# Reordering the first eight attention slots of a cross-attention and ternary feed-forward kernel

### Which function is being tuned?

```python
def xattn(query, key, value, mask, Wq, bq, Wk, bk, Wv, bv, Wo, bo):
    q = heads(query @ Wq + bq) / scale
    k = heads(key @ Wk + bk)
    v = heads(value @ Wv + bv)
    scores = jnp.einsum('bhqd,bhkd->bhqk', q, k)
    scores = jnp.where(mask[:, None, None, :] == 0, NEG_INF, scores)
    attn = jax.nn.softmax(scores, axis=-1)
    ctx = jnp.einsum('bhqk,bhkd->bhqd', attn, v)
    return ctx.transpose(0, 2, 1, 3).reshape(B, Qlen, HDIM) @ Wo + bo

def weight_quant(w):
    scale = 1.0 / jnp.clip(jnp.mean(jnp.abs(w)), 1e-05)
    return jnp.clip(jnp.round(w * scale), -1.0, 1.0) / scale

def ffn(x, w_gate, w_up, w_down):      # bitlinear: act_quant(x) @ weight_quant(w).T
    return bitlinear(jax.nn.silu(bitlinear(x, w_gate)) * bitlinear(x, w_up), w_down)

x = x + xattn(layernorm(x), ctx, ctx, mask, ...)
out = x + ffn(layernorm(x), ...)
```

### What does the change do?

- SP loads the mask to four partitions (the first of each head's 32) instead of 128; GpSimd clears the rest beforehand.
- In slots 0 to 4 TensorE turns x and runs the next slot's Q projection in a new order: x tile 4 is turned in slot 0 behind the Q projection and no longer ahead of it, x tile 5 likewise and into another bank (PV).
- GpSimd normalizes tile 6 behind the first spread; in slots 0 to 4 the norm of tile s+7 comes ahead of the low part of attention, and the low parts of Wo are made in slots 2 to 4.
- ScalarE starts the sums of absolute weights behind slot 0's exponentials and K, no longer ahead of them. VectorE's norms of tiles 4 to 7 move behind Q's low part.
- The sum of weights of slot 7 goes to bank DEN, behind the Q projection, instead of PJ ahead of x's turn.
- At the seam GpSimd makes the low part of attention of slot 30 at the head of slot 31's duties.

```diff
--- before.py
+++ after.py
@@ -307,7 +307,7 @@
         spread_out, res_out, rstd2_step, s_gu_out = (
             sem("spread_out"), sem("res_out"), sem("rstd2_step"), sem("s_gu_out"))
 
-        IDENT_DONE, POOL_SETUP = 10, 16
+        IDENT_DONE, POOL_SETUP = 10, 17
 
         block = stack.enter_context(nc.Block())
 
@@ -405,7 +405,10 @@
             load_wk(1)
             load_wv(1)
             load_wq(1)
-            sp.dma_start(neg_in[:].rearrange("p b n -> p (b n)"), mask_row.broadcast_to([P, B * SK])).then_inc(mask_in, 16)
+            sp.wait_ge(setup_pool, IDENT_DONE + 1)
+            for hl in range(HG):
+                row = slice(hl * DH, hl * DH + 1)
+                sp.dma_start(neg_in[row].rearrange("p b n -> p (b n)"), mask_row).then_inc(mask_in, 16)
             load_x(4)
             load_x(5)
             load_wq(2)
@@ -596,40 +599,50 @@
                                     pattern=[[-1, P]], channel_multiplier=1).then_inc(setup_pool, 1)
             pool.wait_ge(setup_pool, 9)
             nc.gpsimd.tensor_copy(ident16[:], ident[:]).then_inc(setup_pool, 1)
+            nc.gpsimd.memset(neg_in[:], 0).then_inc(setup_pool, 1)
             nc.gpsimd.memset(w_sums[:], 0.0).then_inc(setup_pool, 1)
             nc.gpsimd.memset(k_hi[:, :, SK:P].bitcast(F32), 0.0).then_inc(setup_pool, 1)
             nc.gpsimd.memset(k_lo[:, :, SK:P].bitcast(F32), 0.0).then_inc(setup_pool, 1)
             nc.gpsimd.memset(ones_row[:].bitcast(F32), 1.0).then_inc(setup_pool, 1)
             nc.gpsimd.memset(mask_rows[:, :, SK:P].bitcast(F32), 2 * NEG).then_inc(setup_pool, 1)
-            assert IDENT_DONE + 6 == POOL_SETUP
+            assert IDENT_DONE + 7 == POOL_SETUP
             rstd1_of(0)
             rstd1_of(1)
             pool.wait_ge(bias_in, 32)
             nc.gpsimd.tensor_scalar(bq_sb[:], bq_sb[:], DH ** -0.5, 0.0, ALU.mult, ALU.add).then_inc(setup_pool, 1)
             rstd1_of(2)
             rstd1_of(3)
-            for n in (4, 5, 6):
+            for n in (4, 5):
                 rstd1_of(n)
                 norm1_apply(n)
 
             def slot(s):
                 spread_max(s)
-                if 1 <= s < 5:
+                if s == 0:
+                    rstd1_of(6)
+                    norm1_apply(6)
+                if s == 2:
+                    low_wo(0)
+                if 2 <= s < 5:
                     low_wo(s - 1)
+                if s < 5:
+                    rstd1_of(s + 7)
+                    norm1_apply(s + 7)
                 if 4 <= s < 31:
                     residual(s - 4)
                 if s == 30:
                     residual(27)
                 if s == 31:
+                    low_att(30)
                     residual(28)
                 if s >= 28:
                     norm2_root(Lin(s - 28), s - 28)
                     if s >= 29:
                         steps_of(Lin(s - 29), s - 29)
                     norm2_apply(s - 28, s % 2)
-                if s > 0:
+                if 0 < s < 31:
                     low_att(s - 1)
-                if s + 7 < NS:
+                if 5 <= s < NS - 7:
                     rstd1_of(s + 7)
                     norm1_apply(s + 7)
 
@@ -723,6 +736,8 @@
                     pe.wait_ge(den_step, (s - 2) * 4 + 1)
                 elif s == 0:
                     pe.wait_ge(q_lo_out, 1)
+                if s == 8:
+                    pe.wait_ge(w_step, 1)
                 nc.tensor.transpose(DEN[:, 0:P], part[:].rearrange("p h r j -> p (h r j)"), ident[:])\
                     .then_inc(max_turned, 1)
 
@@ -740,6 +755,8 @@
                 pe.wait_ge(probs_out, s * HG + HG)
                 if s > 0:
                     pe.wait_ge(den_step, s * 4)
+                else:
+                    pe.wait_ge(xn_lo_out, 6)
                 for hl in range(HG):
                     nc.tensor.matmul(PV[hl * DH:(hl + 1) * DH, :], v_sb[0:SK, four, hl * DH:(hl + 1) * DH],
                                      probs[0:SK, hl, :], start=True, stop=True, tile_position=(0, hl * DH))
@@ -779,53 +796,63 @@
             project_q(0, DEN)
             project_kv(0, OX)
             project_kv(1, PV)
-            turn_x(4, PJ)
             pe.wait_ge(setup_pool, POOL_SETUP)
             pe.wait_ge(mask_out, 1)
             pe.wait_ge(pick_out, 1)
 
+            def early_slot(s):
+                head_scores(s)
+                pe.wait_ge(v_out, s + 1)
+                project_q(s + 1, OX)
+                if s == 0:
+                    turn_x(4, PJ)
+                    turn_max(0)
+                    pe.wait_ge(v_out, 2)
+                    turn_x(5, PV)
+                else:
+                    pe.wait_ge(v_out, s + 2)
+                    turn_x(s + 5, PJ)
+                    turn_max(s)
+                    value_product(s - 1)
+                take_max(s)
+                pe.wait_ge(xn_lo_out, 5 if s == 0 else s + 6)
+                project_kv(s + 2, PJ)
+
             def slot(s):
+                t = s - 5 if s < 31 else 27
                 head_scores(s)
-                if s == 7:
-                    pe.wait_ge(w_abs_out, CHUNKS)
-                    nc.tensor.matmul(PJ[:, 0:CHUNKS], ones[:], w_sums[:], start=True, stop=True).then_inc(w_sum, 1)
-                    pe.wait_ge(w_step, 1)
-                if s < 5:
-                    pe.wait_ge(v_out, s + 1)
-                    project_q(s + 1, OX)
                 if s + 5 < NS:
-                    if s == 0:
-                        pe.wait_ge(xn_lo_out, 5)
-                    elif s <= 5:
+                    if s == 5:
                         pe.wait_ge(v_out, s + 2)
                     turn_x(s + 5, PJ)
-                if s >= 5:
-                    pe.wait_ge(v_out, min(s + 2, NS))
-                    if s == 31:
-                        pe.wait_ge(x1_out, 27)
-                    project_o(s - 5 if s < 31 else 27, OX)
+                pe.wait_ge(v_out, min(s + 2, NS))
+                if s == 31:
+                    pe.wait_ge(x1_out, 27)
+                project_o(t, OX)
                 turn_max(s)
-                if s > 0:
-                    value_product(s - 1)
-                if s < 5:
-                    take_max(s)
+                value_product(s - 1)
                 if s + 5 < NS:
                     pe.wait_ge(xn_lo_out, s + 6)
-                if 5 <= s < NS - 1:
+                if s < NS - 1:
                     project_q(s + 1, PJ, 0, 1)
-                if s >= 5:
-                    take_max(s)
-                if 5 <= s < NS - 1:
+                take_max(s)
+                if s < NS - 1:
                     project_q(s + 1, PJ, 1, 3)
+                if s == 7:
+
+                    pe.wait_ge(w_abs_out, CHUNKS)
+                    pe.wait_ge(den_step, (s - 1) * 4 + 1)
+                    nc.tensor.matmul(DEN[:, 0:CHUNKS], ones[:], w_sums[:], start=True, stop=True).then_inc(w_sum, 1)
                 if s + 2 < NS:
-                    if s >= 5:
-                        pe.wait_ge(x1_out, s - 4)
-                    project_kv(s + 2, OX if s >= 5 else PJ)
+                    pe.wait_ge(x1_out, s - 4)
+                    project_kv(s + 2, OX)
                 if s == 30:
                     pe.wait_ge(x1_out, 26)
                     project_o(26, OX)
 
-            for s in range(NS):
+            for s in range(5):
+                early_slot(s)
+            for s in range(5, NS):
                 slot(s)
 
             def gate_up(t, u, four, pair=None):
@@ -996,37 +1023,47 @@
             high_wq(0)
             for n in range(1, 4):
                 turned_x(n, SC[n])
-            high_wq(1)
             act.wait_ge(setup_pool, POOL_SETUP)
             projected_q(0, DEN)
+            high_wq(1)
             projected_k(0, OX)
             projected_k(1, PV)
-            turned_x(4, PJ)
-            high_wq(2)
-            high_wq(3)
 
             def slot(s):
                 if s >= 5 and s + 5 < NS:
                     turned_x(s + 5, PJ)
-                if 4 * s < CHUNKS:
+                if s == 0:
+                    projected_q(1, OX)
+                    turned_x(4, PJ)
+                    turned_x(5, PV)
+                    high_wq(2)
+                    high_wq(3)
+                if 1 <= s < CHUNKS // 4:
                     sum_abs(4 * s)
                     sum_abs(4 * s + 1)
-                if s < 5:
+                if 1 <= s < 5:
                     projected_q(s + 1, OX)
                     turned_x(s + 5, PJ)
-                if 4 * s < CHUNKS:
+                if 1 <= s < CHUNKS // 4:
                     sum_abs(4 * s + 2)
                 if 0 <= s - 8 < CHUNKS:
                     ternary(s - 8)
                 exponentials(s)
                 if 5 <= s < NS - 1:
                     projected_q(s + 1, PJ)
+                if s < 5:
+                    projected_k(s + 2, PJ)
                 if s > 0:
                     high_att(s - 1)
-                if 1 <= s < 5:
```

(116 more changed lines are left out.)

### Where does the old version spend its time?

The page is one execution under the profiler, slowest core; times in us unless marked ns, Lnnn a source line. Parts: engine busy times, 40 slices in busy tenths (PEclk is TensorE's granted clock), DMA queues, the critical chain, the costliest instruction groups (busy, mean ns, idle before and its releaser), DMA issues.

```text
span 746.0 us, 13496 instructions
## 1 busy us (share of the span) xinstructions
PE 724.4 (97%) x4182; PEld 416.1 (56%) x4182; DVE 571.2 (77%) x1235; ACT 488.9 (66%) x680; POOL 300.5 (40%) x340
## 2 busy tenths in 40 slices
PE   8898989999999999999999999999999999999997
PEld 7565666767676676766655444444444444444443
DVE  6687767787777778766776688888888888888874
ACT  3688435556555555655554678888788777887873
POOL 4555736555454655532665122333223332233300
PEclk9999999999999999999999999999999999999999
DMA  9967342534444353437277356555565555555552
GB/s 313 367 217 283 112 133 95 170 119 149 134 134 155 115 170 103 137 113 270 100 242 251 99 114 155 150 139 127 128 154 147 138 126 130 152 145 142 128 99 81
DMA packets 126790, 116.32 MB, mean 156 GB/s; under 512 B 87967, under 2 KB 88991, under 8 KB 126743
## 3 DMA queue, kind: packets, MB, share of 16 engines
q1 hardware_dynamic: 126455, 115.72, 52.5%
q10 hardware_dynamic: 288, 0.00, 0.0%
HBM read 72.18 MB, written 23.07 MB: 128 GB/s over the span
## 4 chain that ended last, share of the span: by engine, by line
PE 81%; POOL 5%; ACT 4%; issue 4%; DVE 4%; DMA 3%; SPq 0%; POOLq 0%; DVEq 0%; ACTq 0%
PE bank L859 13%; PE bank L764 12%; PE bank L843 12%; PE bank L845 12%; PE bank L697 11%; PE bank L744 4%; PE bank L712 3%; PE bank L748 3%; PE bank L674 3%; PE bank L677 3%; DMA w_abs<-in_w_all 3%; PE bank L664 2%; PE bank L733 2%; ACT hid L1049 1%; ACT gate L1042 1%
## 5 line engine op out<-in xcount | busy, mean ns | idle before, releaser
L843 PE MATMUL bank<-w_tern,xq_b 128*128 128x512 bf16 x512 | 194.0, 379 | 3.3 <-DVE hid L1316 2.2
L845 PE MATMUL bank<-w_tern,xq_b 128*128 128x512 bf16 x512 | 194.0, 379 | 0.0
L960 ACT ACTIVATE probs<-bank 128x512 f32<-128x512 f32 x128 | 66.1, 603 | 108.5 <-PE bank L733 108.4
L859 PE MATMUL bank<-w_tern,hid_t 128*128 128x512 bf16 x512 | 129.8, 379 | 0.0
L1042 ACT ACTIVATE gate<-bank,s_gu 128x512 f32<-128x512 f32 x128 | 86.5, 677 | 54.1 <-PE bank L845 53.7
L1316 DVE TENSOR_TENSOR hid<-bank,gate 128x512 f32<-128x512 f32 x128 | 88.1, 688 | 37.6 <-ACT gate L1042 35.1
L572 POOL TENSOR_TENSOR ve<-mv,consts 128x1 f32<-128x1 f32 x32 | 6.1, 191 | 214.8 <-DVE mv L1202 214.8
L1319 DVE TENSOR_REDUCE hmax<-hid 128x1 f32<-128x512 f32 x128 | 87.8, 686 | 4.4
L843 PEld LDWEIGHTS bank<-w_tern,xq_b 128*128 128x128 bf16 x512 | 50.0, 98 | 69.8 <-issue 12.3
L1049 ACT ACTIVATE hid<-hid,consts,hq 128x1024 f32<-128x1024 f32 x62 | 76.6, 1235 | 13.7 <-DVE hq L1333 13.7
L1153 DVE TRANSPOSE_TENSOR_REDUCE part<-bank 128x16 f32<-128x512 f32 x128 | 80.2, 684 | 6.5 <-PE bank L716 6.5
(11 more groups left out here) (112 smaller groups left out, 1282.3 us busy)
## 6 DMA issues: line engine op xcount, KB each, us to landing
w_abs<-in_w_all SPq DMA_DIRECT2D x24, 512.0 KB, 5.9
w_raw<-in_w_all SPq DMA_DIRECT2D x24, 512.0 KB, 5.2
x_in<-in_x SPq DMA_DIRECT2D x32, 256.0 KB, 3.2
x_res<-in_x SPq DMA_DIRECT2D x32, 256.0 KB, 3.2
x_d<-x SPq DMA_DIRECT2D x32, 256.0 KB, 2.1
xl<-x_d SPq DMA_DIRECT2D x32, 256.0 KB, 2.7
x_b<-x_d SPq DMA_DIRECT2D x32, 256.0 KB, 3.1
out_y<-y_out SPq DMA_DIRECT2D x32, 256.0 KB, 2.0
```

What stands on the lines that cost most here:

```text
L843: nc.tensor.matmul(gates[:], xq_b[:, four, c, :], w_tern[:, unit_place(u), c, :], start=(c == 0), stop=(c == KC - 1))
L845: mm_ = nc.tensor.matmul(ups[:], xq_b[:, four, c, :], w_tern[:, unit_place(FU + u), c, :], start=(c == 0), stop=(c == KC - 1))
L859: mm_ = nc.tensor.matmul(YB[two][:], hid_t[:, four, quarter * KC + c, :], w_tern[:, unit_place(2 * FU + quarter), c, :], start=(quarter == ...
```

### What were the times without the change?

| | us |
|---|---|
| measured time, median of 3 runs | 748.7 (748.65 to 748.87) |
| the profiled execution, its own time | 747.75 |
| its span in the trace | 746.0 |
| TensorE busy in the span | 724.4 (97%) |
| VectorE, ScalarE, GpSimd busy | 571.2, 488.9, 300.5 |

### What was expected?

TensorE was taken to bound the kernel, with a few named waits in the first eight slots. Gains of 2.7, 2.6 and 1.0 us (6.3), plus 0.5, less 0.3 for fuller VectorE queues, gave 6.5: 742.2 us, between 739.5 and 745.5.

### Faster or slower?

The edit hardly moved the run time (-0.42%).

The changed kernel takes 746.15 us (median) against 749.2 us for the kernel before, measured beside it, ratio 0.9958 with a 95% interval of 0.9941 to 0.9975: 1.9 to 4.4 us faster, where 6.5 us were forecast. Single executions scatter by some 5 us, and with them the granted clock of TensorE: the changed kernel ran from 743.4 us at 0.998 to 749.0 us at 0.991. The profiled execution took 745.99 us, with a span of 744.2 us; TensorE was busy for 722.6 us of it (97%), where it had been busy for 724.4. The two profiled executions lie only 1.8 us apart (745.99 against 747.75), so what is read from the two traces accounts for about 1.8 us of the gain.

What follows compares the result with a forecast made beforehand.

Steps and rivals of the forecast that it cites:

- the term for these early slots: Slots 0 to 4: the new order gains 2.7 us in slots 2 to 4 and 0.5 us in slots 0 and 1.
- The sum of weights: Slot 7: moving the sum of weights to another bank removes the 2.6 us wait ahead of x's turn.
- The seam: At the seam low_att(30) releases the attention sums sooner, so the 1.1 us wait for att_hi goes: about 1.0 us.
- The spread in slots 2 to 4: Norm ahead of the low part of attention frees the spread from GpSimd's older duties: about 0.9 us per slot, 2.7 together.
- Slots 0 and 1: Waits for x's norm and first spread shrink, but ScalarE's later weight sums hold slot 1's end: 0.5 us gain counted.
- The rival of the prediction: Late ring makes every q evacuation of slots 1 to 5 wait 2 us: 10 us lost, about 752 us; slower 0.05.

### Why was the prediction wrong?

The forecast was 742.2 us, a gain of 6.5 us; the measured time is 746.15 us against 749.2, a gain of 1.9 to 4.4 us. The direction was right, the size and the range (739.5 to 745.5) were not.

The main cause of the gain is the move of slot 7's sum of weights to another bank: by itself it gave 744.44 us against 748.3 (ratio 0.9948, 0.993 to 0.9966), as much as the whole change (0.9958). The main cause of the shortfall is the new order of slots 0 to 5, which was to bring 3.2 us: alone it made the kernel slower, 752.99 us against 749.06 (ratio 1.0037, 1.0018 to 1.0056).

The step that failed is the term for these early slots. It gave 2.7 us to the waits for the spread in slots 2 to 4 and 0.5 us to slots 0 and 1, and it had nothing for slot 5. The traces show this in its place (one execution each; the old order is a kernel that has only the new bank and the earlier low part at the seam, and whose clock did not fall; K and V of slot 3 are projected at the end of slot 1, and take_max is the group of matmuls that subtracts the spread maxima):

| TensorE, us | old order | new order |
|---|---|---|
| from the start to K and V of slot 3 | 37.23 | 38.98 |
| from there to the take_max of slot 4 | 30.80 | 29.38 |
| from there to the take_max of slot 5 | 11.76 | 14.75, of which 1.65 a fall of the clock |

Step by step:

- **The sum of weights, forecast 2.6 us: right.** TensorE no longer waits for the mean ahead of x's turn, and the way from the take_max of slot 6 to that of slot 7 fell from 14.84 to 11.83 us, in the whole change (94.95 to 106.78) as with the new bank alone. The product itself now stands in the next slot and costs 0.23 us there, so 2.8 us are left.
- **The seam, forecast 1.0 us: right by the traces.** The wait of 1.1 us for the high part of the attention result is gone. From the last take_max to the first low-part product behind the seam it took 11.97 us before (390.56 to 402.53) and 11.03 after (389.51 to 400.54), so 0.94 us, although the stretch ahead of it grew by 0.4 us. The times can't tell so small a part: with the bank alone the kernel took 744.44 us, with bank and seam 743.69, and the intervals overlap.
- **The spread in slots 2 to 4, forecast 2.7 us: mis-sized, 1.4 to 1.7 us.** The reading was right that GpSimd's duties held the spread back. But only about 0.5 us of each 0.97 us wait went in slots 2 and 3, for VectorE came to be the limit there; and in slot 4, where the wait fell to 0.16 us, a new one of 0.50 us for the copied maxima (part) took its place. By the traces the new order itself brought this about (no run changes this alone): GpSimd's low part of attention, an operation with two inputs, now runs while VectorE makes the operand of the spread. The cast of the maxima took 0.49 and 0.50 us in slots 2 and 3 instead of 0.18, the copy in slot 4 1.25 us instead of 0.20, and each ended within 0.05 us of the low part. Before, the norm stood there and the cast took 0.18. From K and V of slot 3 to the take_max of slot 4 the way is 29.38 us after (38.98 to 68.36) against 31.04 before (38.58 to 69.62) and 30.80 in the old order of the table.
- **Slots 0 and 1, forecast 0.5 us: a loss.** It was foreseen that ScalarE's later sums of weights, fed by their loads, would hold up Q's and x's evacuation in slot 1, and that the slot would end about where it did. K and V of slot 3 do start at 38.98 us against 38.58, but that is luck: the older trace had lost 1.6 us in slot 0 to a fall of the clock. With the clock at full speed and the old order of these slots they start at 37.23 us. The new order is 1.3 us ahead at the take_max of slot 1 (35.52 against 36.80) and then waits 2.96 us for the low part of x; in two more executions with this order of slots 0 and 1 K and V of slot 3 start at 37.91 and 38.32, so the loss is 0.7 to 1.8 us. With ScalarE's evacuations put ahead of those sums in slot 1 this wait was gone, but the kernel took 745.07 us against 748.3 (ratio 0.9961, 0.9942 to 0.9981), no shorter than the whole change; what the wait costs the kernel stays open.
- **Slot 5: the step that the prediction left out.** It took the new order of GpSimd as pure gain for the spread and did not ask what waits for the duty that was put behind. In slot 4 the low part of attention now stands behind the norm of a tile that isn't turned until slot 6, and behind a residual. The output projection of slot 5 needs that low part and waited 2.59 us for it, where it had waited 0.34 us. With this one duty put back ahead of the norm the wait was gone and the kernel took 741.36 us against 748.3 (ratio 0.9918, 0.9889 to 0.9947), which is near the forecast.
- **The clock: not in the sum at all.** TensorE fell to the lower of its two levels (granted clock 0.50) behind some of the new waits and not behind others. With the early reorder alone the mean granted clock was 0.986 to 0.995 against 0.990 to 0.998 before, and at an equal 0.995 only about 0.4 us of the 2.8 us loss by the ratio was left. The traces show more: with the 1.65 us of the fall taken out, the new order stands 1.7 us behind the old one at the take_max of slot 5 (83.11 against 79.79 us). The 1.65 us are the difference of two executions with the same 2.6 us wait in slot 5, one with the fall behind it (14.75 us from the take_max of slot 4 to that of slot 5) and one without (13.10). So between 0.4 and 1.7 us of the loss are the waits themselves, and the rest goes with the clock. Whether a given wait brings a fall isn't settled: the 2.6 us wait in slot 5 came with one in two profiled executions and with none in a third.

The rival of the prediction, late loads of the weight chunks that make slots 1 to 5 each wait 2 us, did not come about: only slot 1 waited for them.

### What carries over to other kernels?

Moving one duty forward on an in-order engine pushes another back: for each one pushed back, find its reader and the time at which that reader comes, before counting the gain. Credit a wait only down to the next producer that is nearly as late: read in the trace when the input of the late operand was itself ready. Look also at what runs on the other engine while a short operation of the critical chain runs: here a new neighbour made a copy of 0.20 us take 1.25. And before two traces are set slot against slot, compare the granted clock of the stretches: a single fall of the clock (some 1.6 us here) can look like the gain of a reorder.

### What did the runs show of the hardware?

- A VectorE copy of 128x64 fp32 in SBUF, 0.196 us as a rule, took 1.25 us when GpSimd had just begun a two-input operation, and ended with it (65.96 against 65.92 us); this is the wait for part in slot 4 of the changed kernel:

```profile
64.64 1.28 POOL L559 TENSOR_TENSOR att_lo<-rden,att_hi 128x512 fp32r<-128x512 f32 x1
64.71 1.25 DVE L1194 COPY part<-part 128x64 f32<-128x64 f32 x1
...
66.02 0.33 PE L741 MATMUL bank<-ident,part 128*128 128x128 f32 x1 [0.50 <-DVE part L1194]
```

  The Trainium skill, page "SBUF — State Buffer", section "Who interferes with whom", says that a VectorE copy or cast in a two-port mode and a GpSimd instruction share a port pair that the first to start holds for its whole length. By that rule, the trace agrees for GpSimd's two-input operations: in the changed kernel the copy of part or the cast of the maxima began under one of them four times, and each time it ended 0.03 to 0.05 us behind it. For the norm, which takes one tile as input, the trace agrees only in part: a cast begun 0.42 us ahead of its end took 0.45 us (slot 0 of the changed kernel), but in the midst of it the cast took its usual 0.18 us, as here in the kernel before. That the copy and the cast ran in such a mode, no run shows.

```profile
56.15 2.08 POOL L536 TENSOR_SCALAR x_in<-x_in,mv,rstd 128x512 f32<-128x512 f32 x1
...
56.84 0.18 DVE L1164 CAST m_hi<-m_all 128x32 fp32r<-128x32 f32 x1
```

- One fall of TensorE's clock to the lower level (granted clock 0.50 from 78.4 to 81.8 us) made the stretch around it 1.65 us longer (14.75 us against 13.10). A wait of 1.9 us had gone before such a fall in the kernel before (TensorE resumed at 19.9 us, the clock fell by 21.7), while a wait of 2.96 us (slot 1 of the changed kernel) was followed by none.
- The mean granted clock of a whole execution moved between 0.991 and 0.998 for one and the same program, and the time with it: four executions at 0.995 took 744.65 to 745.14 us and five at 0.991 took 747.94 to 748.96 us. The clock isn't all of the scatter: the kernel before took 746.86 to 747.61 us in six executions at 0.997 and 747.73 to 748.81 us in five at 0.998.
